# Moving the down-projection's scale and residual sum of tiles 0 to 24 from VectorE to ScalarE and GpSimd, and one recurrence product ahead of a clip

## The diff under test

In phases 5 to 29 the last sum of tile p-5 leaves VectorE. ScalarE scales the down product into `x_out` after `silu_half(p - 2, 0)` and before the tanh of step 1; GpSimd adds `x2` to it after its products for step 5. `x2` gets a fifth buffer, and the waits for the down bank and for `d_step` count ScalarE's scaling. Separately, `kept_high(p, 1)`, which forms the product of step 0's state, is put ahead of `h_clipped(p - 3)` on VectorE.

```diff
--- before.py
+++ after.py
@@ -52,7 +52,8 @@
 KEPT_ON_VECTOR = {(0, 1), (0, 2), (0, 4), (0, 5), (0, 6), (0, 7), (1, 1), (2, 1)}
 FIRST_PHASE, LAST_PHASES = -3, 30
 END_TILE = TILES - 1
-SHARED_OUTPUTS = (TILES - 4, TILES - 3)
+SHARED_OUTPUTS = tuple(range(TILES - 7)) + (TILES - 4, TILES - 3)
+X2_RING = 5
 
 
 def gated_recurrence_ffn(nc, x, ctx_t, wi, bi, wg, bg, a, bm, wo, bo, decay, w_gate, w_up, w_down, out):
@@ -119,7 +120,7 @@
 
 
         x_res = ring("x_res", RING, [P, DIM])
-        x2 = ring("x2", RING, [P, DIM])
+        x2 = ring("x2", X2_RING, [P, DIM])
         y = sb("y", [P, DIM])
         y_max, y_step, y_scale = sb("y_max", [P, 1]), sb("y_step", [P, 1]), sb("y_scale", [P, 1])
         y_round = sb("y_round", [P, DIM])
@@ -220,6 +221,9 @@
             after(eng, state_done[s - 1], tile)
             return state[tile % 2][:, :, s - 1, :]
 
+        def scaled_outputs(tile):
+            return sum(t <= tile for t in SHARED_OUTPUTS)
+
         def steps_taken(tile, s):
 
             return active(tile) and (tile, s) != (0, 0)
@@ -332,10 +336,12 @@
                                         ALU.mult).then_inc(xn_done, 1)
 
             def added_output(tile):
+                if not active(tile):
+                    return
                 after(pool, out_done, tile - 1)
-                pool.wait_ge(down_scaled, tile - SHARED_OUTPUTS[0] + 1)
+                pool.wait_ge(down_scaled, scaled_outputs(tile))
                 xo = x_out[tile % 2]
-                nc.gpsimd.tensor_tensor(xo[:, :], xo[:, :], x2[tile % RING][:, :], ALU.add).then_inc(out_done, 1)
+                nc.gpsimd.tensor_tensor(xo[:, :], xo[:, :], x2[tile % X2_RING][:, :], ALU.add).then_inc(out_done, 1)
 
             def add_bias(tile):
                 if not active(tile):
@@ -387,6 +393,7 @@
                 kept_low(pool, nc.gpsimd, p, 4)
                 kept_full(pool, nc.gpsimd, p, 5)
                 kept_low(pool, nc.gpsimd, p, 5)
+                added_output(p - 5)
                 if p == 0:
                     add_bias(0)
                     add_bias(1)
@@ -644,6 +653,7 @@
                     new_state(p, 0)
                 prepare(p, 0)
                 silu_half(p - 2, 0)
+                scaled_output(p - 5)
                 new_state(p, 1)
                 prepare(p, 1)
             h_rounded(26)
@@ -806,7 +816,7 @@
                     after_load(dve, x_loaded, tile)
                 else:
                     after(dve, x2_done, tile)
-                source = (x_in if n == 1 else x2)[tile % RING]
+                source = x_in[tile % RING] if n == 1 else x2[tile % X2_RING]
                 nc.vector.bn_stats(stats[n - 1][:, :], source[:, :]).then_inc(stats_done[n - 1], 1)
 
             def norm_mean(tile, n):
@@ -869,8 +879,8 @@
                     return
                 after(dve, wo_done, tile)
                 after(dve, bo_added, tile)
-                after(dve, out_done, tile - RING)
-                nc.vector.tensor_tensor(x2[tile % RING][:, :], wo_ps[tile % 2], x_res[tile % RING][:, :],
+                after(dve, out_done, tile - X2_RING)
+                nc.vector.tensor_tensor(x2[tile % X2_RING][:, :], wo_ps[tile % 2], x_res[tile % RING][:, :],
                                         ALU.add).then_inc(x2_done, 1)
 
             def normed(tile):
@@ -878,7 +888,7 @@
                     return
                 after(dve, rstd_done[1], tile)
                 after(dve, y_round_done, tile - 1)
-                nc.vector.tensor_scalar(y[:, :], x2[tile % RING][:, :], mv[1][:, 0:1], rstd[1][:, :], ALU.subtract,
+                nc.vector.tensor_scalar(y[:, :], x2[tile % X2_RING][:, :], mv[1][:, 0:1], rstd[1][:, :], ALU.subtract,
                                         ALU.mult).then_inc(y_done, 1)
 
             def y_largest(tile):
@@ -976,7 +986,10 @@
                 if tile == 0:
                     dve.wait_ge(w_meaned, 3)
                 after(dve, h_clip_done, tile)
-                after(dve, out_done, tile - 2)
+                if tile - 2 in SHARED_OUTPUTS:
+                    dve.wait_ge(down_scaled, scaled_outputs(tile - 2))
+                else:
+                    after(dve, out_done, tile - 2)
                 nc.vector.tensor_scalar(d_step[tile % 2][:, :], h_clip[:, :], 1.0 / QMAX, w_mean[:, 2:3], ALU.mult,
                                         ALU.mult).then_inc(d_step_done, 1)
 
@@ -1021,7 +1034,7 @@
                 after(dve, d_step_done, tile)
                 after_load(dve, stored, tile - 2)
                 nc.vector.scalar_tensor_tensor(x_out[tile % 2][:, :], down_ps, d_step[tile % 2][:, :],
-                                               x2[tile % RING][:, :], ALU.mult, ALU.add).then_inc(out_done, 1)
+                                               x2[tile % X2_RING][:, :], ALU.mult, ALU.add).then_inc(out_done, 1)
 
             norm_stats(0, 1)
             norm_mean(0, 1)
@@ -1075,8 +1088,8 @@
                     gate_up_step(p - 2)
                     h_largest(p - 3)
                     scan(p + 2)
+                    kept_high(p, 1)
                     h_clipped(p - 3)
-                    kept_high(p, 1)
                 kept_here(p, 1)
                 prepare(p, 1)
                 if p == 0:
@@ -1085,7 +1098,6 @@
                     carry_over(p + 2)
                 h_inverse(p - 3)
                 h_scaling(p - 3)
-                output(p - 5)
                 residual(p - 1)
                 kept_high(p, 2)
                 kept_here(p, 2)
@@ -1407,7 +1419,7 @@
                     elif tile < END_TILE:
                         pe.wait_ge(before_last_done, 1)
                     if tile - 1 in SHARED_OUTPUTS:
-                        pe.wait_ge(down_scaled, tile - SHARED_OUTPUTS[0])
+                        pe.wait_ge(down_scaled, scaled_outputs(tile - 1))
                     else:
                         after(pe, out_done, tile - 1)
                 if tile == END_TILE and j % (JB // 2) == 0:
```

## What the kernel has to compute

```python
def step(carry, xs):
    r, state = carry
    qt, kt, vt = xs
    r = decay * r + kt * vt
    inp = (qt * r).reshape(B, D) @ Wi.T + bi
    gate = sigmoid(inp @ Wg.T + bg)
    blended = gate * state + (1.0 - gate) * inp
    state = tanh(blended @ A.T + inp @ Bm.T)
    return (r, state), state @ Wo.T + bo

x = x + recurrence(layernorm(x), ctx, ctx)
y = layernorm(x)
hidden = silu(bitlinear(y, w_gate)) * bitlinear(y, w_up)
return x + bitlinear(hidden, w_down)
# bitlinear: rows of the input are scaled to 127 steps and rounded, weights are -1, 0 or 1 times their mean size
```

## The kernel as it stood

| | |
|---|---|
| time, median of 3 (lowest to highest) | 387.79 us (387.1 to 388.3) |
| profiled execution | 386.99 us, its span 384.9 us |
| TensorE busy, share of the span | 369.1 us, 96% |
| VectorE | 342.4 us, 89% |
| ScalarE | 260.6 us, 68% |
| GpSimd | 203.7 us, 53% |
| granted TensorE clock | 1.0 all through |
| the chain that ended last | 85% TensorE, 6% VectorE, 4% issue, 2% ScalarE |
| one phase (180.82 to 191.77 us) | 10.95 us: TensorE busy 10.77, VectorE 10.19, ScalarE 7.66, GpSimd 6.33 |
| the split last sum, tiles 28 and 29 | ScalarE 0.46 us, GpSimd 0.72 us |
| `turn_h`: from issue to landing, 100 to 300 us | shortest 3.0, median 3.3, longest 4.8 us |

### Profiler output for the unedited kernel

One profiled execution on the slowest core, in us unless ns is written; L12 is line 12 of the kernel. 1 busy time (PEld: TensorE's weight loads), 2 busy tenths in 40 slices (PEclk: granted clock), 3 DMA queues, 4 the chain that ended last, 5 costly groups with the idle time before them and its releaser, 6 DMA issues.

```text
span 384.9 us, 16674 instructions
## 1 busy us (share of the span) xinstructions
PE 369.1 (96%) x5880; PEld 327.9 (85%) x5970; DVE 342.4 (89%) x1324; ACT 260.6 (68%) x696; POOL 203.7 (53%) x668
## 2 busy tenths in 40 slices
PE   7999999999999999999999999999999999999985
PEld 3888888999998989999989999999989899998643
DVE  5788989999998999999989999999989999977985
ACT  3868676766767767667667676676676666766664
POOL 3246556655655566556555665565556555644420
PEclk9999999999999999999999999999999999999999
DMA  7911122223353422423333222243333223210131
GB/s 256 395 50 43 43 72 56 72 52 63 83 84 87 84 65 76 57 59 84 85 85 84 76 64 58 59 85 84 83 85 72 68 47 45 57 43 15 44 83 43
DMA packets 51922, 30.31 MB, mean 79 GB/s; under 512 B 34304, under 2 KB 50816, under 8 KB 51456
## 3 DMA queue, kind: packets, MB, share of 16 engines
q1 hardware_dynamic: 50976, 27.93, 29.6%
q10 hardware_dynamic: 864, 1.31, 1.0%
HBM read 17.17 MB, written 4.19 MB: 56 GB/s over the span
## 4 chain that ended last, share of the span: by engine, by line
PE 85%; DVE 6%; issue 4%; ACT 2%; POOL 1%; DMA 1%; another core or an unknown queue 0%; DVEq 0%; SPq 0%; POOLq 0%; ACTq 0%
PE z_bank L1239 28%; PE z_bank L1291 16%; PE front L1271 8%; PE front L1284 7%; PE down_bank L1416 7%; PE z_bank L1325 7%; PE u_bank L1370 5%; PE g_bank L1370 4%; PE front L1336 2%; PE g_bank L1355 1%; PE g_bank L1348 1%; DMA ctx_in<-ctx_t 1%; DVE kept_hi L794 1%; ACT state L446 1%; DVE h_max L995 1%
## 5 line engine op out<-in xcount | busy, mean ns | idle before, releaser
L235 POOL TENSOR_TENSOR kept<-state,scaled_gate 128x32 f32<-128x32 f32 x215 | 56.6, 263 | 115.3 <-ACT state L446 114.2
L446 ACT ACTIVATE state<-z_bank 128x32 f32<-128x32 f32 x256 | 50.5, 197 | 94.1 <-PE z_bank L1239 90.3
L1239 PEld LDWEIGHTS z_bank<-kept_hi,a_part 128*128 128x128 f16 x2040 | 83.1, 96 | 21.2 <-DVE kept_hi L794 7.0
L1239 PE MATMUL z_bank<-kept_lo,a_part 128*128 128x16 f16 x2040 | 90.4, 170 | 1.6 <-POOL kept_lo L243 0.6
L1239 PE MATMUL z_bank<-kept_hi,a_part 128*128 128x16 f16 x2040 | 89.2, 170 | 1.9 <-ACT z_bank L505 0.2
L1239 PEld LDWEIGHTS z_bank<-kept_lo,a_part 128*128 128x128 f16 x2040 | 68.8, 96 | 8.0 <-POOL kept_lo L243 1.5
L243 POOL TENSOR_TENSOR kept_lo<-kept,kept_hi 128x32 f16<-128x32 f32 x215 | 53.2, 247 | 27.2 <-DVE kept_hi L794 15.2
L794 DVE TENSOR_TENSOR kept_hi<-state,scaled_gate 128x32 f16<-128x32 f32 x255 | 49.4, 194 | 17.4 <-ACT state L446 13.9
L1416 PE MATMUL down_bank<-w_q,hq_t 128*128 128x256 bf16 x256 | 55.6, 270 | 0.6 <-ACT hq_t L557 0.5
L522 ACT ACTIVATE silu<-g_bank,gu_step 128x512 f32<-128x512 f32 x64 | 44.0, 687 | 13.5 <-remote 12.1
L932 DVE TENSOR_TENSOR h<-silu,u_bank 128x256 f32<-128x256 f32 x120 | 49.6, 415 | 0.1
(11 more groups left out here) (112 smaller groups left out, 727.9 us busy)
## 6 DMA issues: line engine op xcount, KB each, us to landing
x_in<-x SPq DMA_DIRECT2D x32, 128.0 KB, 2.3
ctx_in<-ctx_t SPq DMA_DIRECT2D x32, 128.0 KB, 2.4
x_res<-x SPq DMA_DIRECT2D x32, 128.0 KB, 2.1
out<-x_out SPq DMA_DIRECT2D x32, 128.0 KB, 1.7
w_f<-w_gate SPq DMA_DIRECT2D x1, 1024.0 KB, 8.4
w_f<-w_up SPq DMA_DIRECT2D x1, 1024.0 KB, 9.7
w_f<-w_down SPq DMA_DIRECT2D x1, 1024.0 KB, 11.0
hq_t<-hq SPq DMA_TRANSPOSE x30, 3.2
```

The costliest lines, as they stand in the source:

```text
L235: ops.tensor_tensor(kept[:, :, :], state_before(eng, tile, s), scaled_gate[tile % 2][:, :, s, :], ALU.mult).then_inc(kept_done[s], 1)
L446: nc.scalar.activation(state[tile % 2][:, :, s, :], z[tile % 2][:, :, s, :], ACT.Tanh, scale=z_scale).then_inc(state_done[s], 1)
L1239: last = nc.tensor.matmul(z[tile % 2][:, n, s, :], a_part[part][:, k, n * P:(n + 1) * P], kept_part[:, k, :], start=False, stop=True, skip ...
```

## Timing with the edit

New time over old: 0.9918, so faster.

The changed kernel takes 384.54 us (median of 7 runs, 384.02 to 386.63) against 387.79 us before; the ratio is 0.9918, with a 95% interval of 0.9893 to 0.9944. That is 3.25 us less.

The account below looks back on a forecast made before the run. The prediction took TensorE to bound the steady phases, busy 10.77 of 10.95 us. It summed 3.3 us for the product less 0.3 to 0.7 us for GpSimd, about 3 us, giving 384.9 us, range 382.8 to 389.5 us.

Parts of the forecast that it names:

- the right late product: VectorE's kept_hi in step 2, once in a phase: it starts at 183.85 us although its state started at 183.49 us.
- The step that failed: VectorE before step 2's product: without the last sum the residual sum starts about 0.4 us earlier, kept_hi 0.13 us sooner.
- The size for each phase: Step 2 on TensorE's path: kept_hi can start 0.13 us sooner; 25 phases times 0.13 us is 3.3 us.
- the weight load's wait of 0.16 us: TensorE in step 2, idle before kept_hi; such waits come to 4.7 us in 27 places, about 0.17 us a phase.
- A loss of 0.3 to 0.7 us: GpSimd before its product of step 6: 0.75 us idle, addition takes 0.72 us, just fits, perhaps 0.03 us lost.
- ScalarE's scaling: ScalarE before the tanh of step 1: 0.7 us is free and the scaling takes 0.46 us.
- The strongest way to be slower: SyncE's late store delays the transpose; at 4.8 us landing it misses the rounding by up to 0.8 us; 395 us or more.

## Afterwards

### Why the time came out as forecast while its cause did not

The forecast was 384.9 us in a range of 382.8 to 389.5 us, and 384.54 us were measured against 387.79 us before. It had the right late product, the right recurrent step and the right sign. It did not see which part of the change frees that product, and the closeness of the number is in part luck.

**Main cause.** The kernel is faster because the residual sum of tile p-1 no longer waits for the last sum of tile p-5. The fifth buffer of `x2` removes that wait and gives the whole gain by itself, without moving the sum off VectorE. With the fifth buffer alone, last sum still on VectorE, the kernel took 385.26 us against 387.99 us (ratio 0.9921, interval 0.9891 to 0.9951); the whole change had 0.9918 (0.9893 to 0.9944). Both shorten the same one of eight recurrent steps, from 1.41 to 1.31 us in 25 phases. With four buffers the residual sum of tile p-1 had to wait until the last sum of tile p-5, the instruction right ahead of it, had finished reading the same buffer; it started 0.61 us behind it, and with five buffers 0.39 us behind it. These 0.22 us made the gated product of step 2 (kept_hi, on VectorE) 0.13 us late. The Trainium skill, in "VectorE: DVE Perf Modes" under "The DRAIN you can't avoid", measured for eight VectorE copies that semaphores between them cost nothing extra. The pair of sums here does not agree: the wait cost 0.22 us, and the measurement decides. The same section says that a next instruction that is not held starts earlier; with that the trace agrees, since the second sum starts 0.39 us after the first, which takes 0.47 us.

**The step that failed.** The forecast said that without the last sum the residual sum would start about 0.4 us earlier and kept_hi 0.13 us sooner. Both happened: the residual sum started 1.12 instead of 1.53 us after the tanh of step 0, kept_hi 0.23 instead of 0.36 us after the tanh of step 1. What failed is the cause behind it. The forecast took the 0.47 us of work for what had to go, and named neither the wait for the buffer nor the fifth buffer. The 0.22 us of that wait were enough.

**What the move brings.** By itself nothing that the times show: with the move and no swap the kernel took 384.63 us, with the fifth buffer alone 385.26 us, intervals of the ratio on top of each other, and the same steps. The move cannot be had without the fifth buffer. With four, the residual sum of tile p-1, ahead of the product of step 2, would wait for GpSimd's addition behind step 5 of the same phase, and that addition comes after step 2: by the order of the program neither would ever start (no run tried it). The move does pay for the swap of the product of step 1 with the clip: with the fifth buffer and the swap but no move the kernel took 386.44 us and the step 1.35 us, and with the move added it is 1.31 us again. VectorE's 0.47 us of work are not free everywhere: with five buffers and the sum put behind the product of step 2, the next step rose by 0.18 us and the kernel took 389.38 us.

**The swap.** The forecast counted nothing for putting the product of step 1 ahead of the clip. In company with the move that holds (384.54 us with it, 384.63 us without): the product came 0.11 us sooner and the step from 0 to 1 stayed at 1.50 us. On the kernel before, the swap alone took 390.52 us, a ratio of 1.0076 (1.0050 to 1.0101), 3.2 us more. There the product left a gap between the clip and the reciprocal that depends on it, where it had been free, and everything down to the last sum came 0.14 us later. The chain clip, reciprocal, scale, last sum, residual sum, product of step 2 was the path, and the forecast did not look at it. Its remark that elsewhere kept_hi starts 0.23 us after its state also leaves out two places of the kernel before: 0.47 us after the tanh of step 0, 0.31 us after that of step 7.

**The size for each phase.** 0.13 us was forecast and 0.10 us measured. kept_hi did come 0.13 us sooner after its tanh, but the weight load's wait of 0.16 us, which the forecast read as TensorE's path, was not the one that counted: the first matmuls, which use kept_hi, start 0.69 us after the tanh in both kernels. What came sooner is the second group of matmuls, through the remainder kept_lo that GpSimd makes from kept_hi. kept_lo now starts 0.61 instead of 0.72 us after the tanh, and cannot gain the full 0.13 us, since GpSimd's own product ahead of it ends 0.53 us after the tanh as before. 25 times 0.10 us is 2.5 us.

**GpSimd and ScalarE.** A loss of 0.3 to 0.7 us was forecast for GpSimd's addition and none is there: its product of step 6 starts 0.27 us after its tanh before and after, and that step stays at 1.31 us. ScalarE's scaling fitted as forecast: it took 0.47 us, and 0.34 us of idle time were left before the tanh of step 1. VectorE was not slowed beside the addition either: its multiplications took 415 ns and its maxima 410 ns on average before and after, and those that overlap the addition 408 and 406 ns. The Trainium skill, "SBUF — State Buffer", section "Who interferes with whom", says that a VectorE instruction with two inputs in SBUF contends with a GpSimd instruction that reads SBUF, and that one with at most one input in SBUF, outside the modes that use two ports, does not. Next to the addition VectorE had a product with one input in PSUM, and a maximum with one input; by that rule they are free, and the trace agrees.

**Luck in the number.** Two terms of the sum were wrong in opposite directions: 3.3 us for the product, where the steps gave about 2.5 us, and a loss of 0.3 to 0.7 us for GpSimd, where there was none. So the sum of about 3 us came close to what was measured (2.4 us in phases 5 to 29 of the profiled execution, 3.25 us between the medians).

**The strongest way to be slower.** It did not happen and it was real. The store on SyncE now waits for GpSimd's addition, and the transpose of the rounded hidden values stands behind it. The forecast put the transpose 2.8 us after the store, at 191 to 192 us instead of 186.18 us. That spacing was no fixed distance: in the kernel before the transpose mostly waited for its values and not for the queue. Behind the late store it came after 1.9 us in this phase (1.9 to 3.6 us in the regular ones), at 190.9 us on the clock of the kernel before (190.08 us in the changed kernel, whose tanh of step 1 is 0.79 us earlier). In the regular phases it was issued 4.9 to 6.6 us after its data and 3.6 to 5.1 us ahead of the next rounding, and landed in 3.2 to 4.8 us, once only 0.09 us ahead of the rounding. With the same addition on GpSimd one step later, exchanged with a bias sum of the same length, the kernel took 393.16 us: ScalarE waited 10.6 us for the transpose in 11 places, about every other phase. Why every other one stays open.

What also stays open: whether the swap and the move together beat the fifth buffer alone by a few tenths of a microsecond. The steps say no, and the intervals cannot tell.

### What to carry to other kernels

When a change has several parts, price each one, the buffer count too. A ring one buffer too short can make an instruction wait for its neighbour on the same engine; here that was a gap of 0.13 us a phase with no releaser named, and a distance from start to start longer than the first instruction. An independent instruction between two dependent ones cost nothing here; moved ahead of the chain it cost its place. When a product is late, follow everything that is made from it: here the remainder on another engine carried the delay, not the weight load whose wait stood out. Where one engine issues all transfers in order, a store that waits holds all transfers behind it, so look up how long before its use each one lands before you delay the store.

### What the runs showed of the hardware

- Two sums of 256 elements on VectorE, one after the other: second start 0.39 us after the first without a wait between them, 0.61 us with a wait for the first one's end (durations 0.47 us, and 0.41 to 0.42 us).
- Dependent instructions on 128x1 tiles on VectorE start 0.20 to 0.23 us apart in the lines shown (clip to reciprocal 0.22 us with another instruction between them, 0.23 us without; reciprocal to scale 0.20 us).
- A weight load on TensorE that waits 0.16 us for its operand need not delay its matmuls: they started 0.69 us after the tanh with that wait and without it. With the operand another 0.14 us later, in the kernel with the swap alone, they started 0.75 us after it.
- A DMA transpose of 128x1024 bf16 values took 3.0 to 4.8 us from issue to landing in the kernel before and 3.2 to 4.8 us in the changed one (100 to 300 us).
